# Eight experts in halves instead of seven, ScalarE takes five second-batch halves out of PSUM, and two weight pieces are split early

## The diff under test

Expert 7 is now computed in halves as well (eight halves for each batch element, eight whole experts). The eight split weights have eight places, the new one over the bias rows and beside them. Expert 0's weights are loaded earlier and are split during the self-attention's fills, and the projection's weights around the fill F10; both were split between the steps of the first two attention units. In the tail one more half of the first element stands ahead of the second element's transposes, and the warm-up products there are five, not ten. ScalarE copies the second element's halves of experts 0 to 4 from PSUM to SBUF before the gates are there, and VectorE multiplies them from SBUF. To make room, the ring of the fp32 exponentials has two buffers instead of four, with a wait of ScalarE for GpSimd's subtraction two steps back.

```diff
NRAW = 4
-ESLOTS = 7
+ESLOTS = 8
 BANKS = 8
...
 PIECES = [("qkv", 0, KD), ("qkv", 1, KD), ("qkv", 2, KD), ("ctx0", 0, KD // 2), ("ctx0", 1, KD // 2), ("xqkv", 1, KD),
-          ("xqkv", 2, KD), ("wo", 0, KD), ("xqkv", 0, KD), ("ctx1", 0, KD // 2), ("ctx1", 1, KD // 2), ("wp", 0, KD)]
-PIECES += [("expert", e, KD) for e in range(E)]
+          ("xqkv", 2, KD), ("wo", 0, KD), ("xqkv", 0, KD), ("ctx1", 0, KD // 2), ("expert", 0, KD), ("ctx1", 1, KD // 2),
+          ("wp", 0, KD)]
+PIECES += [("expert", e, KD) for e in range(1, E)]
 CHUNKS = [(i, kd) for i, (_, _, n) in enumerate(PIECES) for kd in range(n)]
...
-NH = 7
+NH = 8
...
 IDLE_AT = {(5, 1): ("T", 0), (5, 2): ("T", 0), (5, 3): ("T", 0), (5, 5): ("R", 0)}
-IDLE_TAIL = {"tail4": (("T", 1), 10), "tail6": (("G", 1), 8)}
+IDLE_TAIL = {"tail4": (("T", 1), 5), "tail6": (("G", 1), 8)}
 POINTS = [f"M{j}" for j in range(HB + 1)] + STEPS
...
 for _point, _units in (
-        ("tail1", [("E", 4)]), ("tail2", [("X", 1)]), ("tail3", [("E", 5)]), ("tail4", [("T", 1), ("E", 6)]),
+        ("tail1", [("E", 4)]), ("tail2", [("X", 1)]), ("tail3", [("E", 5), ("E", 6)]), ("tail4", [("T", 1), ("E", 7)]),
         ("tail5", [("R", 1)]), ("tail6", [("G", 1), ("I", 1)])):
...
 ON_POOL = {i for i, (piece, _) in enumerate(CHUNKS) if PIECES[piece][0].startswith("ctx")}
-for _unit, _piece in enumerate([PIECE["wp", 0]] + [PIECE["expert", e] for e in range(NH)]):
+for _unit, _piece in ((e, PIECE["expert", e]) for e in range(1, NH)):
...
         SPLIT_LO_AT.setdefault(_point, []).append(_chunk)
-HALF_BANKS = (2, 3, 4, 5, 6, 7, 2)
+HALF_BANKS = (2, 3, 4, 5, 6, 7, 2, 3)
 FULL = list(range(NH, E))
 EBANKS = (0, 4, 6, 2)
+NLATE = 5
...
         ident = at("ident", [P, P], F32)
+        rows_place = cursor[0]
         rows = at("rows", [T, 3 * D + E], F32)
...
         ew = [None] * ESLOTS
+        end, cursor[0] = cursor[0], rows_place
+        ew_hi = at("ew0_hi", [P, KD, D], F16)
+        assert cursor[0] <= rows_place + 2 * D * 4
+        cursor[0] = end
+        ew[0] = ew_hi, at("ew0_lo", [P, KD, D], F16)
...
         cursor[0] = first
-        ew[5] = pair("ew5", [P, KD, D])
+        ew[6] = pair("ew6", [P, KD, D])
         plain = ring("plain", 2, [P, KD, T], F32)
...
             first = cursor[0]
-            ew[i] = pair(f"ew{i}", [P, KD, D])
+            ew[i + 1] = pair(f"ew{i + 1}", [P, KD, D])
             end = cursor[0]
...
         QS = at("QS", [SROWS + 1, HB, KD, NTK], F16)
-        P32 = ring("P32", PR, [P, HB * T], F32)
+        exponentials_place = cursor[0]
+        P32 = ring("P32", PR // 2, [P, HB * T], F32)
         P_hi, P_lo = ring("P_hi", PR, [P, HB * T + PADQ], F16), ring("P_lo", PR, [P, HB * T + PADQ], F16)
         end = cursor[0]
+        cursor[0] = exponentials_place
+        late = ring("late", NLATE, [P, KD, T], F32)
+        assert cursor[0] <= end
         cursor[0] = keys_place
-        ew[6] = pair("ew6", [P, KD, D])
+        ew[7] = pair("ew7", [P, KD, D])
         plain += [at(f"plain{k}", [P, KD, T], F32) for k in (4, 5)]
...
         neg_dist = at("neg_dist", [T, T], F32)
-        assert cursor[0] <= end
-        cursor[0] = end
+        cursor[0] = max(cursor[0], end)
...
         gate_out, gate_ld = sem("gate_out"), [[sem(f"gate_ld{b}_{part}") for part in range(2)] for b in range(LB)]
-        half_mm, half_mul, plain_mul = sem("half_mm"), sem("half_mul"), sem("plain_mul")
+        half_mm, half_ev, half_mul, plain_mul = sem("half_mm"), sem("half_ev"), sem("half_mul"), sem("plain_mul")
         e_mm, e_mul, e_add, y_st = sem("e_mm"), sem("e_mul"), sem("e_add"), sem("y_st")
...
             elif name == "expert" and k == 0:
+                eng.wait_ge(v_ev, LB)
+                eng.wait_ge(ln1.bias, LB)
+            elif name == "expert" and k == 1:
                 eng.wait_ge(q_mm, KD)
-            elif name == "expert" and k == 3:
+            elif name == "expert" and k == 4:
...
                 eng.wait_ge(pv_mm, KD * NC)
-            elif name == "expert" and k == 6:
+            elif name == "expert" and k == 7:
...
             elif name == "expert":
-                last = {1: [("K", KD - 1, 1), ("V", 0, NC - 1)], 2: [("K", NU - 1, 1)], 4: [("V", LB - 1, NC - 1)],
-                        5: [("K", NU - 1, 1), ("V", LB - 1, NC - 1)]}[k]
+                last = {2: [("K", KD - 1, 1), ("V", 0, NC - 1)], 3: [("K", NU - 1, 1)], 5: [("V", LB - 1, NC - 1)],
+                        6: [("K", NU - 1, 1), ("V", LB - 1, NC - 1)]}[k]
                 eng.wait_ge(fill_mm, max(FILL_NO[unit] for unit in last) + 1)
...
             sp.dma_start(router_raw[:], router_w).then_inc(router_ld, 16)
-            for piece in range(3, PIECE["ctx1", 1] + 1):
+            for piece in range(3, PIECE["wp", 0] + 1):
                 load(piece)
...
             stack_keys(0)
-            load(PIECE["wp", 0])
-            load(PIECE["expert", 0])
             sp.wait_ge(q_lo, KD)
...
                 pool.wait_ge(p_exp, n + 1)
-                pool.tensor_tensor(P_lo[r][0:m, 0:HB * T], P32[r][0:m, :], P_hi[r][0:m, 0:HB * T],
+                pool.tensor_tensor(P_lo[r][0:m, 0:HB * T], P32[n % len(P32)][0:m, :], P_hi[r][0:m, 0:HB * T],
                                    ALU.subtract).then_inc(p_los, 1)
...
                 for chunk in chunks_of(PIECE[name, k]):
+                    split(chunk)
...
+            def split_half(name, k, half):
+                for chunk in chunks_of(PIECE[name, k])[half * KD // 2:(half + 1) * KD // 2]:
                     split(chunk)
...
             split_piece("xqkv", 0)
+            split_piece("ctx1", 0)
             evacuate("F6")
             attended_hi(1)
-            split_piece("ctx1", 0)
+            split_piece("expert", 0)
             evacuate("F7")
...
                 act.activation(qx_hi[:, f, :], bank(Q_BANKS[f], P, NTK), ACT.Copy, scale=1.0 / WS).then_inc(q_hi, 1)
+            split_half("wp", 0, 0)
             evacuate("F10")
...
+            split_half("wp", 0, 1)
             act.wait_ge(ident_ld, 16)
...
                 act.activation(P_hi[r][0:m, 0:HB * T], bank(4 + n % 2, m, HB * T), ACT.Exp, scale=SCALE)
-                act.activation(P32[r][0:m, :], bank(4 + n % 2, m, HB * T), ACT.Exp, scale=SCALE).then_inc(p_exp, 1)
+                need(act, p_los, n - len(P32) + 1)
+                act.activation(P32[n % len(P32)][0:m, :], bank(4 + n % 2, m, HB * T), ACT.Exp, scale=SCALE).then_inc(p_exp, 1)
                 evacuate((u, c))
...
             gate_exp(1)
-            for e in range(NH, E):
...
+            def half_out(e):
+                act.wait_ge(half_mm, e + 1)
+                act.activation(late[e][:], blocks(HALF_BANKS[e], width=T), ACT.Copy).then_inc(half_ev, 1)
...
+            split_piece("expert", NH)
+            act.wait_ge(pv_mm, NSTEP)
+            act.wait_ge(p_los, NSTEP)
+            half_out(0)
+            half_out(1)
+            split_piece("expert", NH + 1)
+            for e in range(2, NLATE):
+                half_out(e)
+                split_half("expert", NH + 2 + (e - 2) // 2, e % 2)
+            split_half("expert", NH + 3, 1)
+            for e in range(NH + 4, E):
                 split_piece("expert", e)
...
                 for chunk in chunks_of(PIECE[name, k]):
+                    split(chunk)
...
+            def split_half(name, k, half):
+                for chunk in chunks_of(PIECE[name, k])[half * KD // 2:(half + 1) * KD // 2]:
                     split(chunk)
...
             attended_lo(1)
+            split_half("expert", 0, 0)
             evacuate("F7")
+            split_half("expert", 0, 1)
             dve.wait_ge(out_mm, 2)
...
                                          in1=qx_hi[:, f, :], op0=ALU.mult, op1=ALU.subtract).then_inc(q_lo, 1)
+            split_half("wp", 0, 0)
             evacuate("F10")
+            split_half("wp", 0, 1)
...
             for e in range(NH):
-                dve.wait_ge(half_mm, e + 1)
-                multiply(add_no(e, 1), e, blocks(HALF_BANKS[e], width=T), tokens(1)).then_inc(half_mul, 1)
+                if e < NLATE:
+                    dve.wait_ge(half_ev, e + 1)
+                    src = late[e][:]
+                else:
+                    dve.wait_ge(half_mm, e + 1)
+                    src = blocks(HALF_BANKS[e], width=T)
+                multiply(add_no(e, 1), e, src, tokens(1)).then_inc(half_mul, 1)
             for e in range(NH + 3, NH + 6):
...
+            def half_taken(e):
+                if e < NLATE:
+                    pe.wait_ge(half_ev, e + 1)
+                else:
+                    pe.wait_ge(half_mul, e + 1)
...
             def warm_until(unit, n):
...
-                    pe.wait_ge(half_mul, HALF_BANKS.index(bk) + 1)
+                    half_taken(HALF_BANKS.index(bk))
                 is_split(pe, PIECE["expert", e])
...
                 else:
-                    pe.wait_ge(half_mul, max(k + 1 for k, bank in enumerate(HALF_BANKS) if bank in (bk, bk + 1)))
```

(2 more changed lines are left out.)

## The computation

```python
x = x + self_attention(layernorm(x))            # 16 heads of 32, logits minus softplus(alpha) * |i - j|
x = x + cross_attention(layernorm(x), ctx)      # queries from x, keys and values from ctx, 722 keys
n = layernorm(x)
probs = softmax(n @ router_w.T + router_b)      # 16 experts
top_p, top_i = top_k(probs, 6)
gate = scatter(top_p / sum(top_p))              # zero for the experts not chosen
for e in range(16):
    out = out + n @ expert_w[e] * gate[:, e:e + 1]
x = x + out / sum(gate)
```

## Baseline

| | us |
|---|---|
| median of 3 runs | 253.01 (252.13 to 253.72) |
| the profiled execution's own time | 252.25 |
| its span on the slowest core (core 3) | 250.4 |
| spans of the 8 cores | 243.8 to 250.4 |
| TensorE busy in the span | 224.9 (90%) |
| VectorE, ScalarE, GpSimd busy | 172.3, 151.6, 137.0 |
| granted TensorE clock, core 3, mean | 0.971 |

### Profiler output for the unedited kernel

One profiled execution on the slowest core, in us unless ns is written; L12 is line 12 of the kernel. 1 busy time (PEld: TensorE's weight loads), 2 busy tenths in 40 slices (PEclk: granted clock), 3 DMA queues, 4 the chain that ended last, 5 costly groups with the idle time before them and its releaser, 6 DMA issues.

```text
span 250.4 us, 6386 instructions; the slowest of 8 cores (243.8 to 250.4 us)
## 1 busy us (share of the span) xinstructions
PE 224.9 (90%) x2564; PEld 171.6 (69%) x2564; DVE 172.3 (69%) x314; ACT 151.6 (61%) x370; POOL 137.0 (55%) x133
## 2 busy tenths in 40 slices
PE   7397599999999799898999888988799999999994
PEld 3295256565577465665666556887679899999893
DVE  1758299688342457679897686799434894999743
ACT  2766978995382138877998979589313660953000
POOL 5089804620436006746786955569799108309593
PEclk9889799999999999999999999799799999999999
DMA  7999583200996997008946964001592069470001
GB/s 137 325 282 336 206 317 118 86 35 4 132 235 208 128 131 297 0 3 117 207 194 98 143 276 170 3 3 7 135 388 113 1 123 371 170 317 0 3 0 65
DMA packets 11752, 36.83 MB, mean 147 GB/s; under 512 B 5506, under 2 KB 6274, under 8 KB 8778
## 3 DMA queue, kind: packets, MB, share of 16 engines
q1 hardware_dynamic: 11724, 36.44, 53.0%
HBM read 30.96 MB, written 0.42 MB: 125 GB/s over the span
## 4 chain that ended last, share of the span: by engine, by line
PE 41%; DVE 19%; DMA 11%; POOL 9%; ACT 8%; issue 6%; SPq 3%; POOLq 1%; DVEq 0%; ACTq 0%
PE psum L1225 27%; DVE ew_lo L866 9%; DMA raw<-ctx 7%; POOL acc L616 6%; PE psum L1424 4%; DVE negm L1082 3%; POOL P_lo L602 3%; DMA QS<-qx_hi 2%; PE psum L1481 2%; PE psum L1271 2%; DMA gateB<-gate_scratch 2%; ACT P_hi L832 2%; PE psum L1450 2%; ACT P L833 2%; ACT probs L725 1%
## 5 line engine op out<-in xcount | busy, mean ns | idle before, releaser
L602 POOL TENSOR_TENSOR P_lo<-P,P_hi 128x400 f16<-128x400 f32 (+1 forms) x48 | 52.6, 1106 | 38.8 <-ACT P L833 38.7
L1225 PE MATMUL psum<-nT_hi,ew_hi 128*128 128x100 f16 (+1 forms) x368 | 68.7, 228 | 0.6 <-DVE tmp L979 0.6
L1225 PE MATMUL psum<-nT_lo,ew_hi 128*128 128x100 f16 (+1 forms) x368 | 68.8, 228 | 0.0
L1225 PE MATMUL psum<-nT_hi,ew_lo 128*128 128x100 f16 (+1 forms) x368 | 68.8, 228 | 0.0
L866 DVE SCALAR_TENSOR_TENSOR ew_lo<-raw,ew_hi 128x512 f16<-128x512 f32 x64 | 48.3, 802 | 0.7 <-ACT ew_hi L649 0.7
L649 ACT ACTIVATE ew_hi<-raw 128x512 f16<-128x512 f32 x64 | 37.4, 629 | 14.6 <-DMA raw<-expert_w 11.6
L616 POOL TENSOR_TENSOR acc<-acc,tmp 128x800 f32<-128x800 f32 (+1 forms) x15 | 25.0, 1664 | 26.2 <-DVE tmp L979 24.4
L1225 PEld LDWEIGHTS psum<-nT_hi,ew_hi 128*128 128x128 f16 x368 | 37.0, 101 | 0.9 <-DVE tmp L979 0.8
L1225 PEld LDWEIGHTS psum<-nT_hi,ew_lo 128*128 128x128 f16 x368 | 37.0, 100 | 0.0
L1225 PEld LDWEIGHTS psum<-nT_lo,ew_hi 128*128 128x128 f16 x368 | 36.9, 100 | 0.1
L1082 DVE TENSOR_REDUCE negm<-psum 100x1 f16<-100x722 f32 x32 | 29.0, 908 | 7.9 <-PE psum L1424 7.5
(11 more groups left out here) (158 smaller groups left out, 503.7 us busy)
## 6 DMA issues: line engine op xcount, KB each, us to landing
raw<-expert_w SPq DMA_DIRECT2D x16, 1024.0 KB, 11.9
raw<-xqkv_w SPq DMA_DIRECT2D x3, 1024.0 KB, 10.0
raw<-ctx SPq DMA_DIRECT2D x4, 722.0 KB, 9.0
KS<-k_hi SPq DMA_DIRECT2D x8, 361.0 KB, 6.9
raw<-qkv_w SPq DMA_DIRECT2D x2, 1024.0 KB, 11.7
KS<-k_lo SPq DMA_DIRECT2D x4, 361.0 KB, 10.1
raw<-qkv_w SPq DMA_DIRECT2D x2, 512.0 KB, 7.6
raw<-out_w SPq DMA_DIRECT2D x1, 1024.0 KB, 5.9
```

Source lines behind the costliest of these rows:

```text
L602: pool.tensor_tensor(P_lo[r][0:m, 0:HB * T], P32[r][0:m, :], P_hi[r][0:m, 0:HB * T], ALU.subtract).then_inc(p_los, 1)
L1225: mm = pe.matmul(dst, a, b, start=(n == 0), stop=(n == 3 * KD - 1), skip_group_check=parts > 1)
```

## Forecast, written ahead of the run

The prediction took TensorE to bound the kernel behind the attention. Its terms summed as 253.0 - 0.85 + 0.25 - 0.5 - 0.9 + 0.3 = 251.3 us, put at 251.1 us for the gates' branch, between 248.6 and 253.8 us.

## Timing with the edit

The edit cost 1.1% of the run time.

Over 20 runs each, the changed kernel takes 254.7 us (median), the kernel before 253.0 us. The ratio of the undisturbed runs is 1.0108, with a 95% interval of 1.0085 to 1.0131: slower by about 2.7 us by this ratio, where 251.1 us was forecast. The profiled execution took 253.0 us (252.25 before); its slowest core has a span of 251.2 us.

The account below looks back on a forecast made before the run.

Parts of the forecast that it names:

- TensorE bounds the tail, and its terms are the products it computes and its waits for VectorE: Behind the attention: TensorE is 8.00 us busy of 8.00, or 7.43 where it waits for a multiply of VectorE.
- Splitting one expert: Tail: expert 7 as two halves takes 4.26 us of products against 4.00 us whole, costing 0.25 us.
- Warm-up products: Tail: five fewer give back 0.85 us, as the moved expert half fills the wait for the normalised tokens.
- Banks: Stretch from 230 us: VectorE gets ahead of the banks, most of TensorE's 0.57 us idle goes, 0.5 us taken.
- First attention unit: Attention: the first unit no longer splits the projection weights, which shortens its closing chain of waits; 0.9 us back.
- Ring of two: Attention's last unit: ScalarE waits for GpSimd's subtraction two steps back, late evacuations with it; 0.3 us added.
- strongest counter-case: Attention: ScalarE waits for the two-buffer exponentials ring in all eight units, adding 4 us instead of 0.3, giving 255.0 us.

Follow-up runs that it names:

- second profile of the changed kernel: From a repeat of the changed kernel with no edit, run beside the kernel before: 254.49 us against 251.49 us, ratio 1.0058.

## Looking back

### Why the prediction was wrong

The changed kernel was forecast at 251.1 us and took 254.7 us: slower than the kernel before by 1.08% where 0.75% less was expected.

**Main cause: TensorE runs out of instructions in the tail.** Its program reaches it by DMA in 16 KB pieces of about 250 recorded instructions (21 pieces for 2 x 2,607). That is some 125 products with their weight loads, used up in 5.4 us by the halves' narrow products (186 in 8 us) and in 10.4 us by the whole experts' wide ones (96 in 8 us). In the tail the gates' broadcast and the weight loads issued right after it fill the data queue, and the next piece comes 6 to 14 us after the one before. The kernel before has it late too, 10.0 us after the last one on its slowest core, but by then it computes whole experts, so TensorE is busy 8.00 of 8.00 us. The eighth half makes the same stretch narrow. Now TensorE stands still inside that half, for 0.7, 1.5, 1.8 and 5.1 us on four of eight cores, and the slowest core, which is what counts, is one of them.

What shows it: on the cores that stood still the piece came 9.1 us or more after the one before, on the others 8.5 us or less, in both profiles of the changed kernel, and TensorE always went on 1.3 to 1.6 us after the piece's end. With seven halves instead of eight, take-out and ring of two kept, no core stood still there, although on one the piece came 12 us after the last (at 0.81 of the clock). With the loads of the last experts held back until six halves are done, the kernel took 250.77 us beside 254.49 us on the same chip, 0.8% less by the undisturbed runs. The gates came sooner in that run as well, so a part of the 0.8% may be theirs; and its one profile still has 5.7 and 4.5 us of the idle time on two cores. In the second profile of the changed kernel the slowest core stood still for only 0.4 us and waited 2.0 us for a multiply. So the idle time is shown, and that the loads' timing costs most of the loss; that every slow execution is slow by the idle time is not.

The idle time has a second price. On the core that stood still for 5.07 us the granted clock, full until then, fell to 1.2 GHz 3.7 us into it and stayed there for 6.8 us: 78 products from 212 to 220 us where the kernel reaches 94 to 96 wide ones in 8 us at full clock. From the last exponential to the last addition that core took 77.6 us, the quickest core without the idle time 70.3 us: 7.3 us, of which 5.1 us are the idle time.

The saving that was forecast is partly there, on the wrong cores. In the undisturbed executions of the two kernels beside each other (6 and 17), the quickest core takes 243.8 us on average, before 245.2 us, and the slowest 251.0 us, before 249.5 us. With the loads held it is 244.5 and 248.6 us, which is 0.25% under the kernel before by the ratio (0.9938 to 1.0012), not the 0.75% of the forecast.

Now the steps of the forecast:

- **"TensorE bounds the tail, and its terms are the products it computes and its waits for VectorE."** This is the step that failed. It counted products by their time and put the fetching of TensorE's instructions at nothing, without asking how many instructions each us of products needs, nor what stands on the DMA engines when they are fetched. The runs showed 0.7 to 5.1 us of it on four cores, and 2.2 us more for the clock on one. Splitting one expert was priced at 0.25 us of products; its real price was that the stretch of double instruction rate grew into the one with the full queues.
- **Warm-up products, 0.85 us back.** Not seen in full. From the last exponential to the last addition the quickest core of the changed kernel takes 70.3 us, the quickest of the kernel before 70.5 us. On three cores (2, 4 and 6) a new wait of 1.0 us for the gates stands in it, in two parts. There one product with the mask, in the router's chain on VectorE, took 0.95 us, and 0.17 or 0.18 us on the other cores and on all eight before. On those three it starts 0.1 us into a multiply of GpSimd and ends as that ends (191.51 and 191.47 us on core 2); on the other cores it starts between two instructions of GpSimd, or behind the last. That GpSimd is the reason is read from this, and no run isolates it. Operation lines (start us, us, engine, line, operation), of core 3 of the kernel before and core 2 of the changed one:

```profile
194.46 0.68 DVE L1127 TENSOR_TENSOR ex<-ex,gsum 100x16 f32<-100x16 f32 x1
195.17 0.17 DVE L1128 TENSOR_TENSOR ex<-ex,mask 100x16 f32<-100x16 f32 x1
...
189.85 0.67 DVE L1169 TENSOR_TENSOR ex<-ex,gsum 100x16 f32<-100x16 f32 x1
190.56 0.95 DVE L1170 TENSOR_TENSOR ex<-ex,mask 100x16 f32<-100x16 f32 x1
```

- **Banks, 0.5 us back.** This did not come. TensorE's wait for a multiply, 0.4 to 0.6 us before, is 0.2 to 1.0 us on the cores of the changed kernel that have it, and 1.2 us on two cores at full clock with seven halves and the take-out kept. A likely reason is in GpSimd's rows: beside multiplies from SBUF its addition takes 1.42 us, beside those from PSUM 1.03 us, in the kernel before too, so the take-out slows the adding that VectorE waits for. No run took the take-out away. The two additions, on core 6 of the changed kernel:

```profile
209.18 1.42 POOL L628 TENSOR_TENSOR acc<-acc,tmp 128x400 f32<-128x400 f32 x1 [0.17 <-POOL acc L628]
210.77 1.03 POOL L628 TENSOR_TENSOR acc<-acc,tmp 128x400 f32<-128x400 f32 x1 [0.17 <-POOL acc L628]
```

- **First attention unit, 0.9 us back.** Right, and a little more: the step from the second unit's maxima to the third's, as ScalarE takes them out of PSUM, is 9.92 us instead of 11.07 us on all eight cores, 1.15 us less.
- **Ring of two, 0.3 us lost, or 4 us in the strongest counter-case.** The small number fits: from the third unit's maxima to the last exponential it is 63.8 to 64.5 us before (64.1 on average) and 64.2 to 65.1 us after (64.5 on average). That these 0.4 us are the ring's is not shown. Two of the cores lose 0.7 us in one unit more than the rest, where ScalarE waits 0.9 us for VectorE. The counter-case, that ScalarE waits for GpSimd in every unit, did not happen: no such wait stands among its longest ones. The time ended on that side for another reason, which the forecast did not name.

The Trainium skill, "Runtime: NRT & Kernel Launch", section "Instruction fetch mechanics", says that an engine's instructions are refilled in 16 KiB blocks over a DMA queue, and that crossing a block's boundary is "mostly hidden". The traces agree with the size, and with the hiding at all boundaries of the tail but one. They disagree at that one: 5.1 us, where the queues were full and the products narrow, and there the measurement decides. The Trainium skill, "DMA: Bandwidth & Descriptors", section "Queues, rings and completion order", says that a DMA engine takes turns between its queues, a packet at a time. By that rule a piece should pass the other queue's backlog quickly; here it came 13.8 us after the one before, and no run shows where it was held up.

### What to carry to other kernels

Count TensorE's instructions as well as its products: where products get narrower, the same program lasts half as long, and a fetch that was late without harm becomes an idle time. Before moving narrow products, look at what the DMA queues carry at that moment, and hold back transfers that are not urgent. A wait that the profile calls "issue", at one and the same instruction on several cores, with the next piece of the instruction queue landing 1.3 to 1.6 us before its end, is the sign of it.

### What the runs showed of the hardware

The pieces of TensorE's instruction queue came 12 to 14 us after the last one, on the worst cores, when about 2,000 packets of 400 bytes and 1 MB loads were under way. On one core the piece was also late, 10.8 us after the last, with only 242 data packets in 9.5 us, when these were mostly the weight loads. With those loads held back and the 2,000 small packets kept it came after 5.7 to 9.1 us. From the end of the piece to TensorE's next product it took 1.3 to 1.6 us on twelve cores of three profiles (on one: 208.4 us and 1.0 us of transfer, then 210.74 us). The broadcast itself ran at very different rates on the cores of one execution: its two parts of 400 KB took 6.2 us from issue to landing on core 0 of the changed kernel and 9.7 us on core 6, as a mean of the two.
